# A depthwise convolution of four taps, on VectorE and ScalarE or as diagonal products on TensorE

## What was changed

ScalarE builds four diagonal 128x128 matrices once, one for each tap, from the identity and the tap weights. For each chunk TensorE then forms the convolution as four products that accumulate in `misc`, each diagonal with the input shifted by its tap, two at half-step 6 and two at half-step 7. ScalarE's first tap (half-step 5) and VectorE's three multiply-adds (half-steps 8, 9 and 10) go. SiLU moves from half-step 11 to 8, the B and C projection from 12 to 9, its copy from 13 to 10, the step-size product from 14 to 12, and the first step of the softplus from 15 to 13.

```diff
+        conv_diag = sb("conv_diag", [P, TAPS, P])
...
-            def first_tap(k):
-                act.wait_ge(ht_ready, k + 1)
-                if k % PER:
-                    act.wait_ge(halo, k // PER + 1)
-                act.activation(misc[:, :], h_t[:, k % 2, 0:CH], ACT.Identity, scale=convw_sb[:, 0:1])\
-                   .then_inc(tap0_ready, 1)
+            def tap_weights():
+                act.wait_ge(al_in, 32)
+                act.wait_ge(id_set, 1)
+                for t in range(TAPS):
+                    ac = act.activation(conv_diag[:, t, :], ident[:, :], ACT.Identity, scale=convw_sb[:, t:t + 1])
+                ac.then_inc(taps_set, 1)
...
                 if k >= 2:
                     act.wait_ge(lo_ready, k - 1)
+                    act.wait_ge(hi_ready, k - 1)
                 act.activation(z_pos[:, :], misc[:, :], ACT.Relu, bias=vec[:, DTB:DTB + 1]).then_inc(zdt_used, 1)
...
             act.activation(cond_act[:, :], cond_rows[:, :], ACT.Silu).then_inc(cond_ready, 1)
+            tap_weights()
             act.wait_ge(rstd_done, 1)
...
             modulate_prep(0)
-            act.wait_ge(al_in, 32)
             act.wait_ge(unit_set, 1)
-            first_tap(0)
...
                     if h == 5 and prep:
                         modulate_prep(p)
-                        first_tap(p)
-                    if h == 11 and prep:
+                    if h == 8 and prep:
                         conv_silu(p)
+                    if h == 10 and prep:
+                        copy_rows(p)
                     if h == 13 and prep:
-                        copy_rows(p)
-                    if h == 15 and prep:
                         softplus_ends(p)
...
+            def convolve(k, first, end):
+                if first == 0:
+                    pe.wait_ge(ht_ready, k + 1)
+                    pe.wait_ge(taps_set, 1)
+                    if k % PER:
+                        pe.wait_ge(halo, k // PER + 1)
+                    else:
+                        pe.wait_ge(halo_set, 1)
+                for t in range(first, end):
+                    mm = pe.matmul(misc[:, :], conv_diag[:, t, :], h_t[:, k % 2, t:t + CH],
+                                   start=(t == 0), stop=(t == TAPS - 1))
+                if end == TAPS:
+                    mm.then_inc(conv_ready, 1)
...
             mm.then_inc(mod_ps, 1)
+            convolve(0, 0, TAPS)
             bc_proj(0)
...
+                    if prep and h in (6, 7):
+                        convolve(p, 2 * (h - 6), 2 * (h - 5))
+                    if h == 9 and prep:
+                        bc_proj(p)
                     if h == 12 and prep:
-                        bc_proj(p)
-                    if h == 14 and prep:
                         step_sizes(p)
...
-            def convolve(k, t):
-                h = h_t[:, k % 2, :]
-                if t == 1:
-                    dve.wait_ge(tap0_ready, k + 1)
-                else:
-                    dve.wait_ge(conv_step, (TAPS - 2) * k + t - 1)
-                dve.scalar_tensor_tensor(misc[:, :], h[:, t:t + CH], convw_sb[:, t:t + 1], misc[:, :],
-                                         ALU.mult, ALU.add).then_inc(conv_step if t < TAPS - 1 else conv_ready, 1)
...
-            dve.wait_ge(al_in, 32)
-            dve.wait_ge(halo_set, 1)
-            for t in range(1, TAPS):
-                convolve(0, t)
...
-                    if prep and h in (8, 9, 10):
-                        convolve(p, h - 7)
```

More of the change, by code:

```diff
@@ L247, in adaln_kernel @@
         st_done st2_done mv_done ve_done r_done nt_step nrstd_done rstd_done shift_done
-        xn1 xn2 xnT1 xnT2 ht_ready halo tap0_ready conv_step conv_ready xc_ready bcp_ready rows_ready
+        xn1 xn2 xnT1 xnT2 ht_ready halo taps_set conv_ready xc_ready bcp_ready rows_ready
         dram_in zdt_ready zdt_abs zdt_used eneg_ready eone_ready lone_ready miss_ready lzero_ready base_ready
@@ L261, in adaln_kernel @@
          st_done, st2_done, mv_done, ve_done, r_done, nt_step, nrstd_done, rstd_done, shift_done,
-         xn1, xn2, xnT1, xnT2, ht_ready, halo, tap0_ready, conv_step, conv_ready, xc_ready, bcp_ready, rows_ready,
+         xn1, xn2, xnT1, xnT2, ht_ready, halo, taps_set, conv_ready, xc_ready, bcp_ready, rows_ready,
          dram_in, zdt_ready, zdt_abs, zdt_used, eneg_ready, eone_ready, lone_ready, miss_ready, lzero_ready, base_ready,
```

## The program it belongs to

```python
h  = layernorm(x) * (1 + ca) + sa
# depthwise causal convolution over time, 4 taps for each feature, and SiLU
xc = silu(conv(h, conv_w) + conv_b)           # xc[t, d] from h[t-3 .. t, d]
dt = softplus(xc @ x_proj_dt_w.T @ dt_proj_w.T + dt_proj_b)
B, C = xc @ B_proj_w.T, xc @ C_proj_w.T       # 16 states
state = exp(dt * A) * state + dt * B * xc      # over time, for each feature and state
x  = x + ga * (sum(state * C) + D * xc)
h  = layernorm(x) * (1 + cb) + sb
# router: softmax, 2 of 8 experts; expert(h) = silu((h@w1+b1) * (h@w3+b3)) @ w2 + b2
x  = x + gb * (sum of 2 routed experts + a shared expert)
```

## Baseline

| | before |
|---|---|
| median of 3 runs | 565.04 us (564.79 to 569.06) |
| profiled execution, its own time | 568.21 us |
| span of the core in it | 566.4 us |
| mean granted TensorE clock | 0.917 |
| TensorE (PE) busy | 442.6 us, 78% |
| VectorE (DVE) busy | 456.2 us, 81% |
| ScalarE (ACT) busy | 359.0 us, 63% |
| GpSimd (POOL) busy | 350.6 us, 62% |
| chain that ended last, by engine | PE 43%, ACT 21%, DVE 9%, issue 7%, POOL 4% |

### Profiler output for the unedited kernel

The page is one execution under the profiler, slowest core; times in us unless marked ns, Lnnn a source line. Parts: engine busy times, 40 slices in busy tenths (PEclk is TensorE's granted clock), DMA queues, the critical chain, the costliest instruction groups (busy, mean ns, idle before and its releaser), DMA issues.

```text
span 566.4 us, 6392 instructions
## 1 busy us (share of the span) xinstructions
PE 442.6 (78%) x1634; PEld 251.4 (44%) x1634; DVE 456.2 (81%) x865; ACT 359.0 (63%) x607; POOL 350.6 (62%) x397
## 2 busy tenths in 40 slices
PE   3202414967998999897997899879979798997997
PEld 3001313634554655464553545455536454543543
DVE  2569989699988998899979997899889998752542
ACT  3592547389747984598658864897478636345443
POOL 2639898975877578566967586667785786401000
PEclk9999855699898979989999799898988999899899
DMA  7085664563354535445344534354434361000000
GB/s 203 6 270 171 200 205 167 186 204 135 128 176 149 151 128 182 134 135 188 131 153 147 169 121 154 138 168 149 148 119 137 142 207 53 19 1 19 1 2 19
DMA packets 32329, 75.25 MB, mean 133 GB/s; under 512 B 3268, under 2 KB 15508, under 8 KB 32292
## 3 DMA queue, kind: packets, MB, share of 16 engines
q1 hardware_dynamic: 31916, 74.81, 40.0%
q10 hardware_dynamic: 376, 0.03, 0.0%
HBM read 72.16 MB, written 2.62 MB: 132 GB/s over the span
## 4 chain that ended last, share of the span: by engine, by line
PE 43%; ACT 21%; DVE 9%; issue 7%; POOL 4%; DVEq 0%; ACTq 0%; POOLq 0%
PE y_bank L789 12%; ACT decay L563 9%; PE p_bank L759 4%; ACT work L571 3%; PE p_bank L767 3%; PE r_bank L778 3%; PE p_bank L760 3%; DVE h_s L1038 3%; PE p_bank L763 3%; PE x_bank L724 3%; PE p_bank L769 3%; PE p_bank L768 2%; ACT L510 2%; ACT xn L504 2%; DVE work L1056 2%
## 5 line engine op out<-in xcount | busy, mean ns | idle before, releaser
L462 POOL TENSOR_TENSOR hc<-h_s,c_all 128x512 f32<-128x512 f32 x88 | 115.2, 1309 | 39.4 <-DVE h_s L1038 39.4
L571 ACT ACTIVATE work<-p_bank,vec 128x512 f32<-128x512 f32 (+1 forms) x104 | 70.6, 679 | 78.4 <-PE p_bank L763 78.4
L789 PE MATMUL y_bank<-work,w_sb 128*128 128x512 f32 (+1 forms) x208 | 120.3, 666 | 0.0
L466 POOL TENSOR_TENSOR acc<-acc,hc 128x512 f32<-128x512 f32 x88 | 113.5, 1290 | 6.9
L1047 DVE SCALAR_TENSOR_TENSOR work<-p_bank,vec,work 128x512 f32<-128x512 f32 (+1 forms) x104 | 77.2, 742 | 37.9 <-ACT work L571 34.8
L1027 DVE TENSOR_TENSOR in_bank<-u_bank,b_all 128x512 f32<-128x512 f32 x128 | 88.3, 690 | 7.7 <-DMA b_all<-bc_scratch 5.1
L563 ACT ACTIVATE decay<-dt_sb,a_neg 128x512 f32<-128x512 f32 x128 | 81.4, 712 | 14.3 <-DVE dt_sb L954 14.3
L1056 DVE TENSOR_TENSOR work<-r_bank,work 128x512 f32<-128x512 f32 x88 | 60.0, 682 | 28.8 <-issue 17.7
L1038 DVE TENSOR_TENSOR_SCAN h_s<-decay,carry,in_bank 128x512 f32<-128x512 f32 x64 | 81.4, 1273 | 0.4
L586 ACT ACTIVATE work<-work 128x512 f32<-128x512 f32 (+1 forms) x104 | 62.4, 621 | 28.5 <-PE y_bank L789 18.3
L1038 DVE TENSOR_TENSOR_SCAN h_s<-decay,in_bank 128x512 f32<-128x512 f32 x64 | 77.6, 1213 | 0.6
(11 more groups left out here) (149 smaller groups left out, 673.4 us busy)
## 6 DMA issues: line engine op xcount, KB each, us to landing
b_all<-bc_scratch SPq DMA_DIRECT2D x64, 512.0 KB, 3.9
c_all<-bc_scratch SPq DMA_DIRECT2D x64, 512.0 KB, 3.8
x_sb<-in_L_attn_x_dram SPq DMA_DIRECT2D x8, 256.0 KB, 4.7
out_dram<-o_sb SPq DMA_DIRECT2D x8, 256.0 KB, 2.4
work<-in_L_ffn_w_dram SPq DMA_DIRECT2D x2, 704.0 KB, 5.4
w_sb<-in_L_ffn_w_dram SPq DMA_DIRECT2D x1, 704.0 KB, 10.1
bc_scratch<-bc_rows SPq DMA_DIRECT2D x8, 64.0 KB, 4.3
decay<-in_L_wmod_dram SPq DMA_DIRECT2D x1, 384.0 KB, 4.0
```

The source lines that it names most:

```text
L462: pool.tensor_tensor(hc[:, t % 2, :], h, c_all[:, slot(k, n), :], ALU.mult).then_inc(cmul, 1)
L466: pool.tensor_tensor(a, a, hc[:, t % 2, :], ALU.add).then_inc(acc_step, 1)
L571: act.activation(u3[0:m, g % 2, :], p3_bank[0:m, :], ACT.Identity, bias=vec[0:m, B3 + j:B3 + j + 1])\
L789: pe.matmul(y_bank[:, :], w2_sb[0:m, j, :], hg[0:m, g % GRING, :], start=(q == 0), stop=(q == JA - 1))\
```

## On the chip

The edit cost 1.1% of the run time.

The kernel takes 573.63 us after the change (572.32 to 574.57, 4 runs) against 566.22 us before (564.79 to 569.06, 4 runs): a ratio on record of 1.0111, 95% interval 1.0064 to 1.0157. It is slower by about 1%. The ratios on record come from the fast runs alone (they leave out the slowest of the 19 runs named next), and they are not the quotients of the medians; that of these two medians is 1.0131. The kernel before scatters more than that interval suggests: over 19 further runs it took 563.97 to 572.59 us, median 568.66 us. The seven of them with a mean granted clock of 0.920 or more took at most 566.48 us, the twelve with 0.918 or less at least 568.27 us. The profiled execution after the change took 572.32 us, with a span of 570.6 us and a mean granted clock of 0.904.

A forecast was written before the change was run, and what follows sets the result against it. No single engine was taken to bound a steady stage: VectorE is fullest in its first quarter, TensorE holds the long middle. Seven steady stages cost 7 us, the first chunk even: 565.0 + 7 = 572 us, between 559 and 582.

The forecast's parts named there:

- The price of a product: TensorE, each steady stage: a float32 product of 128x128 by 128x512 takes 0.86 us, four take 3.4 us.
- the lower clock: TensorE: the four added products would take more than 3.4 us there; no size given.
- The 1 us per stage: Each steady stage: TensorE enters its own stretch 0 to 2.6 us later, 1 us in the likeliest case.
- seven equal stages: Seven steady stages cost 7 us together; stages without a convolution do not change.
- VectorE's relief: First quarter of each stage: three VectorE steps of 0.745 us removed, 2.2 us, one of them seen on the chain.
- VectorE waits for the routing weights: Taps stand ahead of the product spreading those weights on in-order TensorE, so VectorE's multiplication waits; no separate size.
- the 3.6 us of idle time in the first quarter: TensorE's gap at full clock, which four products could nearly fill; 1.4 us if VectorE's 2.2 us shorten that quarter.
- The start: First chunk's convolution, ahead of the steady stages: counted as even, no gain or loss.

## Afterwards

### Why the prediction came out right, and which terms were off

**The outcome and its main cause.** 572 us was forecast, between 559 and 582, most likely slower by over 1%; the kernel took 573.63 us against 566.22 us, a ratio on record of 1.0111 (1.0064 to 1.0157; the two medians give 1.0131). The cause is TensorE's added time in the five stages that run all experts. There the four float32 products put 3.44 us into a stretch that TensorE now fills alone, and each stage grows by 2.0 us (299.26 to 309.36 us for the five), at a granted clock of 0.93 before and 0.94 after. With three of the four products left out in these stages they took 295.14 us; with the products kept for the first three chunks only, the kernel took 563.25 us, less than the 568.66 us of the kernel before beside it.

**The price of a product was right.** The step-size product, which has the same form, was taken as the measure: 0.86 us, 3.4 us for four. In a loaded stage the chain shows 3.44 us for the four taps. The chain gives 0.23 us to a product of the experts with as many columns in the float32r format, so the plain float32 product is 3.7 times as long. The Trainium skill, "FP8 and Floating Point Precision", section "TensorE Precision Notes", says that true FP32 takes four passes through the array; this trace is near that. The forecast added that the products take more at the lower clock, without a figure. In the start, stage 0 and stage 1 the four of a chunk took 5.94, 5.89 and 6.77 us from the start of the first to the end of the last, against 3.60 us, measured alike, in a loaded stage; for most of them their records stood 0.85 us apart in place of 0.43 us.

**The 1 us per stage was too small, and it was put on too many stages.** The forecast counted seven equal stages, one for each chunk prepared in the loop, at 1 us. Five of them lost 2.0 us; stage 1, in which the experts only begin, gained 2.7 us, and stage 0 0.4 us. The total lies near the forecast because these errors went opposite ways; that part is luck. The step that failed is the one that multiplied a full stage by seven without a look at the stages with fewer experts.

**What shortened stage 1 was not the relief of VectorE, as the two traces read.** The SiLU behind the convolution starts 16.3 us into the stage in both traces, so the convolution itself gained nothing. What follows on TensorE did: the router's product, the B and C projection, the step size, six products of the experts and the start of the residual, 22 records in either kernel. The chain and the stretch, before (start, length, what; then columns as in the table of engines: length, PE, PEld, DVE, ACT, POOL, clock, DMA):

```profile
99.63 1.87 PE x_bank L844 x8
101.50 1.85 PE misc L734 x2
107.85 0.86 PE x_bank L798 x2
99.63:108.71 9.08, 9.08 (x22) 5.33 (x23) 6.81 (x11) 3.17 (x6) 8.84 (x8) 0.56 0.68 208
```

and after:

```profile
98.31 1.04 PE misc L748 x2
99.36 0.99 PE x_bank L859 x8
103.00 0.86 PE x_bank L813 x2
98.31:103.86 5.55, 5.51 (x22) 3.11 (x23) 4.79 (x8) 3.58 (x6) 5.47 (x5) 1.00 0.53 189
```

The same records took 9.08 us at a granted clock of 0.56 and 5.55 us at 1.00: 3.5 us less, more than the whole gain of the stage. Before, the clock rose to 2.4 GHz 107.7 us into the span, after TensorE had worked from 97.65 us with one break of 0.9 us; after the change it rose at 97.0 us, when TensorE had been at the four taps since 90.77 us. No run separated the clock from the move, so this cause is read and not shown by experiment. All five traces with products in stage 1 give it 49.1 to 49.3 us.

**VectorE's relief does not count where TensorE is full.** The forecast said that VectorE would wait where it now works. That holds. With three multiply-adds of the old size given back to VectorE in the five loaded stages, these took 310.13 us against 309.36 us, and the kernel 572.12 us. By rows of the profile before, VectorE looked like the engine to relieve: 81% of the span against TensorE's 78%, and 13.39 of 13.50 us in the first quarter of a loaded stage. But over the five loaded stages the two were busy alike, 268.9 us of VectorE and 268.3 us of TensorE in 299.26 us, and the chain of waits passed from TensorE to VectorE and ScalarE and back. With 3.44 us more on TensorE the chain of one loaded stage stayed there for 32.0 us without a break. The Trainium skill, "Perfetto Trace Analysis", section "Identifying the Most-Contended Engine", says to take the engine with the highest occupancy as the most contended one and to optimise it first, with a caution about TensorE's busy time. Taken over the whole kernel before, that rule picks VectorE. The five loaded stages show that the pick is not enough: with less work on VectorE and the work moved to TensorE they are longer.

**That VectorE waits for the routing weights was the wrong reason for the loss.** The forecast made much of the taps standing ahead of the product that spreads those weights. The wait is real: it rose from 11.0 us in the trace before to 24.3 us. But with the taps put behind that product it fell to 15.9 us, a part of the way back, and the kernel still took 573.72 us; another wait of VectorE, behind ScalarE, grew from 31.5 to 45.2 us instead. The amount of work on TensorE counts, not that place in its order.

**The idle time that absorbed a part.** Of 3.44 us added, 2.0 us show in each loaded stage. TensorE's idle time there fell by 0.9 us for each stage (31.0 to 26.7 us for the five); where the remaining half microsecond went, no run shows. The forecast took the 3.6 us of idle time in the first quarter as room that the products could nearly fill; far less was filled, and why is not shown.

**The start was not even.** The forecast set the first chunk at zero. Its step size comes 2.8 us later than before (30.49 against 27.67 us): the four products took 5.94 us there, from 13.90 to 19.84 us. Yet the first scan starts 1.5 us earlier, because before the change it had waited not for the step size but for the rows of B. In the kernel before (start, length, operation, with the wait before it):

```profile
16.10 0.38 DVE L906 BATCH_NORM_AGGREGATE mv<-stats 128x2 f32<-128x6 f32 x4
...
16.64 0.23 POOL L407 TENSOR_SCALAR ve<-mv 128x4 f32<-128x4 f32 x1 [8.54 <-DVE mv L906]
...
23.74 1.35 POOL L437 TENSOR_SCALAR_AFFINE_SELECT sel_expert<-sel_expert 8x1408 bf16<-8x1408 bf16 x1
...
34.16 0.70 DVE L1027 TENSOR_TENSOR in_bank<-u_bank,b_all 128x512 f32<-128x512 f32 x1 [5.06 <-DMA b_all<-bc_scratch]
```

and after the change:

```profile
13.36 0.38 DVE L923 BATCH_NORM_AGGREGATE mv<-stats 128x2 f32<-128x6 f32 x4
...
13.90 0.23 POOL L408 TENSOR_SCALAR ve<-mv 128x4 f32<-128x4 f32 x1 [5.59 <-DVE mv L923]
...
20.88 1.35 POOL L438 TENSOR_SCALAR_AFFINE_SELECT sel_expert<-sel_expert 8x1408 bf16<-8x1408 bf16 x1
...
31.95 0.70 DVE L1030 TENSOR_TENSOR in_bank<-u_bank,b_all 128x512 f32<-128x512 f32 x1
```

Without its taps VectorE reaches the norm of the second chunk 2.7 us earlier. GpSimd waits for that norm and builds the expert selector only after it, 2.9 us earlier now, and SyncE's queue holds the store of the B and C rows behind the copies of that selector: it was issued at 28.11 us before and is issued at 25.25 us now. So the rows arrive earlier. This chain is read from the two traces; no run undid it alone.

**What stays open.** The part after stage 6, which the change does not touch, is 1.3 us shorter in the trace of after, and shorter by 1.2 to 2.7 us in those of the four experiments; no run says why. The profiled pair differs by 4.1 us (568.21 and 572.32 us) and the medians by 7.4 us; with the scatter of the kernel before, the runs do not settle which is nearer.

### What to carry to other kernels

Before work is moved from a full engine to another, the rows of each kind of stage have to be read apart: here the same move went with 2.7 us less in a stage with TensorE at 67% (34.8 of 52.0 us) and lost 2.0 us in each stage where TensorE and VectorE were both busy for nine tenths. Where two engines are that close, relief of one is worth little as soon as the other is loaded further; the chain of waits through a whole stage shows how thin the margin is. A gain has to be followed to its rows as well: the one of stage 1 came with TensorE's clock, which rose earlier, and not with the load taken from VectorE. Such a move can also be made for some chunks only: with the products for the first three chunks the kernel took 563.25 us, against 568.66 us before.

### What the runs showed of the hardware

- A wait that one reorders away can come back elsewhere: 8.4 us less behind TensorE, 13.7 us more behind ScalarE, and the same time of the kernel.
- At the start the weight loads of the convolution's records stood 0.85 us apart up to 18.31 us, where the eight records of a loaded stage take 3.44 us, 0.43 us each. The profile gives a granted clock of 1.00, the level of 2.4 GHz, for 14.0 to 18.3 us, but that is no measurement: the trace's first clock record lies at 18.5 us. From 90.8 to 96.9 us, where there are records, the same products stood 0.85 us apart at a granted clock of 0.50, the level of 1.2 GHz; the spacing at the start is that of the lower level.
- Work moved to TensorE early went with an earlier rise of its clock, in stage 1 from 107.7 to 97.0 us of the span, and 22 records behind it took 5.55 us in place of 9.08 us.
- A tap as a float32 product costs 0.86 us of TensorE at 2.4 GHz (1.7 us at 1.2 GHz, two records 0.85 us apart) against 0.745 us of VectorE: the move saves no engine time, it only shifts it.
